# Order of three projections in a recurrence: gate's z ahead of lambda's l, and lambda's evictions and prefix scans one level later

### What is the reference?

```python
xz = jnp.einsum('btd,ed->bte', x, Win)
xi, z = jnp.split(xz, 2, axis=-1)
log_lam = -C * jax.nn.softplus(omega) * jax.nn.sigmoid(jnp.einsum('bti,ji->btj', xi, Wl) + bl)
lam = jnp.exp(log_lam)
v = jnp.einsum('bti,ji->btj', xi, Wv) + bv
h0 = xi[:, 0]
def step(h_prev, inp):
    x_t, v_t, lam_t = inp
    vh = jnp.sum(v_t * h_prev, axis=-1, keepdims=True)
    vv = jnp.sum(v_t * v_t, axis=-1, keepdims=True)
    Qh = h_prev - 2.0 * v_t * (vh / vv)
    h = lam_t * Qh + (1.0 - lam_t) * x_t
    return (h, h)
...
return jnp.einsum('bti,di->btd', jax.nn.silu(z) * h, Wout)
```

### What does the change do?

In TensorE's stream the projections of a pass come as z, l, v where they came as l, z, v, and the waits for the banks follow that order. ScalarE evicts all four z units first, then loads the sigmoid table and evicts unit 0 of l; units 1 and 2 of l come after the eviction of level 0's product, unit 3 after that of level 1. VectorE's prefix scan of chunk n - 1 stands where that of chunk n stood, and the fourth comes after the last level.

```diff
--- before.py
+++ after.py
@@ -178,12 +178,10 @@
             def project(kind, G, par, c, k0=0, k1=KD):
                 if k0 == 0:
                     start = isinstance(G, int) and G == 0
-                    before = {"l": ("x", 1), "z": ("l", 0), "v": ("z", 0), "x": ("v", 0)}
-                    if start:
-                        before.update(l=("z", 0), v=("l", 0))
+                    before = {"z": ("x", 1), "l": ("z", 0), "v": ("l", 0), "x": ("v", 0)}
                     if not (start and kind == "z"):
                         te.wait_ge(ev[before[kind][0]], CT * (G - before[kind][1]) + c + 1)
-                    if kind == ("z" if start else "l") and c == 0:
+                    if kind == "z" and c == 0:
                         te.wait_ge(ld[f"x{par}"], (G - par + 2) * (8 * KD))
                 for k in range(k0, k1):
                     last = multiply(kind, par, c, k)
@@ -295,7 +293,7 @@
                                 project(kind, g + 1, nxt, c, k0, k1)
                         elif do_zl:
                             n = i - 1 - CT
-                            project("lzv"[n // CT], g + 2, par, n % CT, k0, k1)
+                            project("zlv"[n // CT], g + 2, par, n % CT, k0, k1)
 
                 stream(0, P0_AT)
                 if chain:
@@ -425,23 +423,24 @@
                         act.wait_ge(pe["x"], CT * G + c + 1)
                         act.activation(seg(X[nxt], c), bank_view(c), ACT.Copy).then_inc(ev["x"], 1)
                 if do_zl:
+                    table(1, ACT.Silu)
+                    for c in range(CT):
+                        evac_z(g + 2, c)
                     table(0, ACT.Sigmoid)
                     if chain:
                         act.wait_ge(s_h, NCH * (g + 1) + 1)
-                    for c in range(CT):
-                        evac_l(g + 2, par, c)
-                    table(1, ACT.Silu)
-                    for c in range(2):
-                        evac_z(g + 2, c)
+                    evac_l(g + 2, par, 0)
                 before_last = do_vx and not do_zl
                 if before_last:
                     deviation(0)
                 for lv in range(len(LEVELS)):
                     if do_vx:
                         evac_y(G, lv)
-                    if do_zl and lv < 2:
-                        evac_z(g + 2, lv + 2)
+                    if do_zl and lv == 0:
+                        evac_l(g + 2, par, 1)
+                        evac_l(g + 2, par, 2)
                     if do_zl and lv == 1:
+                        evac_l(g + 2, par, 3)
                         table(2, ACT.Exp)
                     if do_zl and lv == 2:
                         evac_v(g + 2, par, 0)
@@ -694,8 +693,8 @@
                     t_start(g + 1, nxt)
 
                 for n in range(NCH):
-                    if do_zl:
-                        prefix(g + 2, par, n)
+                    if do_zl and n > 0:
+                        prefix(g + 2, par, n - 1)
                     if before_last:
                         if n == 0:
                             inverse(0)
@@ -709,6 +708,8 @@
                         if n == NCH - 1:
                             chain_start(g + 1, nxt, 0)
                         level(g + 1, nxt, n)
+                if do_zl:
+                    prefix(g + 2, par, NCH - 1)
                 if before_last:
                     moments(4, 5)
                 if do_chain:
```

### Where does the old version spend its time?

How to read it: one execution, slowest core, us unless ns; L and a number is a source line. 1 busy time by engine, 2 the same in 40 slices (tenths; PEclk the granted TensorE clock), 3 DMA queues, 4 the chain that set the end, 5 groups by cost and what they waited for, 6 DMA issues and landing times. The chain is left out here.

```text
span 706.7 us, 23844 instructions
## 1 busy us (share of the span) xinstructions
PE 581.9 (82%) x10043; PEld 355.9 (50%) x10048; DVE 567.0 (80%) x1781; ACT 342.6 (48%) x768; POOL 14.4 (2%) x26
## 2 busy tenths in 40 slices
PE   5899999998899989999878299898778544657996
PEld 2344444443444444444466177676676332545884
DVE  4047797997979888898988579866989888886995
ACT  1376554645445563654511154454124241756897
POOL 0000000000000000000000140000001000000000
PEclk9999999999999999999999699998558555556999
DMA  9001010100101002000100250002000000000113
GB/s 307 2 1 31 2 31 4 31 3 3 31 3 31 3 3 67 2 31 4 61 3 1 62 139 3 2 3 68 15 5 1 1 2 4 3 4 1 59 62 120
DMA packets 22480, 21.34 MB, mean 30 GB/s; under 512 B 1066, under 2 KB 20837, under 8 KB 22373
## 3 DMA queue, kind: packets, MB, share of 16 engines
q1 hardware_dynamic: 22373, 19.77, 9.1%
HBM read 15.58 MB, written 4.19 MB: 28 GB/s over the span
## 5 line engine op out<-in xcount | busy, mean ns | idle before, releaser
L176 PE MATMUL bank<-x_all 128*128 128x512 f32 x512 | 252.8, 619 | 15.7 <-DMA x_all<-in_x_t 7.6
L176 PEld LDWEIGHTS bank<-x_all 128*128 128x128 f32 x512 | 88.9, 192 | 93.3 <-issue 77.8
L1112 PE MATMUL b_bank<-wout,HG 128*128 128x256 f32 x176 | 45.5, 403 | 13.1 <-PEq L736 12.5
L1112 PEld LDWEIGHTS b_bank<-wout,HG 128*128 128x128 f32 x176 | 33.0, 198 | 19.3 <-issue 12.6
L521 DVE TENSOR_TENSOR_SCAN S<-keep,lam 128x528 f32<-128x528 f32 x32 | 39.9, 1255 | 2.0 <-DVE St L590 1.2
L631 DVE TENSOR_TENSOR_SCAN H<-lam,E 128x528 f32<-128x528 f32 x32 | 40.2, 1258 | 1.1
L1486 PE MATMUL c_bank<-unit,Zd 32*32 32x32 bf16 x616 | 20.8, 193 | 23.6 <-DVE Zd L1717 19.6
L1439 PE MATMUL c_bank<-tri,Zd 32*32 32x32 f32 x1472 | 29.5, 253 | 10.7 <-issue 9.0
L364 ACT ACTIVATE lam<-bank,bias 128x512 f32<-128x512 f32 x32 | 20.1, 693 | 36.8 <-DVE H L631 32.6
L1717 DVE TENSOR_TENSOR_SCAN Zd<-F,Zd 128x65 bf16<-128x65 bf16 x93 | 32.8, 353 | 4.4 <-ACT F L1582 0.8
L1677 DVE TENSOR_TENSOR_SCAN HG<-HG 128x65 f32<-128x65 f32 x92 | 32.6, 354 | 4.5 <-ACT HG L1593 1.1
(11 more groups left out here) (253 smaller groups left out, 1248.2 us busy)
## 6 DMA issues: line engine op xcount, KB each, us to landing
x_all<-in_x_t SPq DMA_DIRECT2D x16, 256.0 KB, 3.0
x_all<-in_x_tok SPq DMA_DIRECT2D x8, 512.0 KB, 5.4
out_y<-x_all SPq DMA_DIRECT2D x8, 512.0 KB, 2.9
HG<-in_wlv_t SPq DMA_DIRECT2D x1, 2048.0 KB, 11.1
x_all<-in_win_t SPq DMA_DIRECT2D x1, 1024.0 KB, 4.9
ctxT<-in_ctx_t SPq DMA_DIRECT2D x1, 616.0 KB, 5.4
HG<-in_win SPq DMA_DIRECT2D x1, 512.0 KB, 6.3
wout<-in_wout_t SPq DMA_DIRECT2D x1, 512.0 KB, 7.4
```

Source lines behind the costliest of these rows:

```text
L176: return te.matmul(PJ[c][:, :], lhs, xT[:, par, k, :, :], start=(k == 0), stop=(k == KD - 1))
L1112: last = te.matmul(PO[n % 2][:, 0:D], token_tile(HG[:, c], i), wout[:, c, :], start=(c == 0), stop=(c == CT - 1))
```

### How fast was the old version?

| | |
|---|---|
| median of 3 runs | 716.39 us (709.47 to 717.11) |
| the profiled execution: its time, its span | 708.78 us, 706.7 us |
| TensorE matmul, VectorE, ScalarE busy | 581.9, 567.0, 342.6 us |
| one stretch of 43 us (254 to 297 us), about one pass: TensorE, VectorE, ScalarE busy | 40.82, 38.29, 22.49 us |
| clock granted to TensorE in that stretch | 1.00 |

### Faster or slower?

Run time went up by 4.6%.

The changed kernel took 745.51 us, the median of 6 runs (739.93 to 748.35), against 712.79 us (706.25 to 717.11, 6 runs) before: slower by a ratio of 1.0464, 95% interval 1.0385 to 1.0542, or 33 us. The profiled execution spans 743.4 us where that of before spans 706.7. Executions of the kernel before spread over some 15 us (706 to 722), so ratios are given with their intervals, and those of the experiments leave out slow runs, which lay over 1.5% above the fastest of their kernel.

What follows compares the result with a forecast made beforehand. The prediction took VectorE to set the recurrence's time, busy some 38 of about 42 us a pass. Its terms, +4.2 us in each of seven passes, made +29 us on 716.4, taken as 742 us for possible overlap, range 730 to 750.

Steps and rivals of the forecast that it cites:

- The scan's wait pushes level 1 by 2.2 us a pass.: Prefix 0, ahead of level 1 on VectorE, waits for lambda unit 3's eviction; level 1 moves from 202.77 to about 205.0.
- The fourth scan stands bare, +1.3 us, and the next pass's U waits for V, +1.1 us.: After level 3: bare scan +1.26 us; ScalarE's 4.5 us before U start only then, against VectorE's 3.4, so U waits +1.1.
- TensorE's stall for the eviction gives back only 0.4 us a pass.: Lambda's eviction no longer stalls TensorE (0.63 us of matmuls idle); VectorE's 0.45 us wait at the gram product mostly goes.
- Levels 2 and 3 keep their pace and carry it on.: In the doubling levels behind level 1: no further delay, the 2.2 us passed on unchanged.
- The forecast's sum: Per pass: -0.4 gram product, +2.2 level 1, +1.3 bare fourth scan, +1.1 U's wait, giving +4.2 us.
- The forecast's way to the other side: Lambda's last unit ready before the scan, only TensorE's stall counts: about 703 us; faster by over 1% had chance 0.04.

### Why the forecast of a slowdown held, and which of its steps missed

The main cause of the 33 us is the wait for lambda's last unit. The first prefix scan needs all four units of lambda, and in the new order unit 3's matmuls run behind level 1's first product, so the scan, and everything that stands behind it on VectorE, waits 2.44 us in each of seven passes. With unit 3 evicted a level earlier, without waiting for its own matmuls, and all else as changed, the kernel took 721.8 us instead of 745.5: 24 of the 33 us. The rest, 9 us, is about what the late prefix scans cost by themselves (10 to 14 us, below).

- **The scan's wait pushes level 1 by 2.2 us a pass.** Right: level 1's reader came 4.20 us after level 0's end, where it came after 2.24, so 2.0 us later; over the seven passes it is 1.9 us.
- **The fourth scan stands bare, +1.3 us, and the next pass's U waits for V, +1.1 us.** Right in mechanism, and each part in size: the scan is bare for 1.18 us (from its start at 227.61 to the gate's at 228.79), and U waits 1.0 us (7.1 us in seven passes). Their sum was too high: from level 3's reader to U it took 7.66 us where it had taken 6.11, so 1.55 and not 2.4 more. With VectorE's scans alone moved, lambda still made first, the kernel took 723.8 us, slower than before by a ratio of 1.0197 (1.0126 to 1.0268), or 10 to 14 us.
- **TensorE's stall for the eviction gives back only 0.4 us a pass.** Right for the wait in front of the gram product, which went from 0.45 us to none in six of seven passes; half of it came back in front of level 0. With z ahead of l in TensorE's stream, but lambda's units evicted without waiting for theirs and the scans at their old places, the time was that of before (713.9 us, ratio 1.0012).
- **"Levels 2 and 3 keep their pace and carry it on."** Wrong; this step failed. They lost 2.0 us a pass (14.1 us in seven). The late scan leaves TensorE without work for 2.0 us, after which its granted clock falls from 1.00 to 0.84 and 0.73 (means of two stretches of 4 us, 0.50 at its lowest), and a pair of matmuls takes 1.70 to 1.85 us instead of 1.12. With 1.9 us of matmuls put into that gap, nothing else touched, the clock stayed at 1.00 in the levels, these waits fell from 22.0 to 8.2 us, and the kernel took 737.4 us instead of 745.5. The forecast counted the wait, and not what the engine does that is made to wait. The Trainium skill (TensorE: Matmul & The Clock Gate, Part 1) says that the array's clock is set by how busy TensorE has been of late; the trace agrees, with the idle 2.0 us ahead of the fall and no fall in the levels where they are filled.
- **What was left out on the other side.** The kernel before had waits of its own at the end of a pass: 3.7 us in all for the chain's product, 1.5 us for U and its neighbour, and 0.3 us in each of six passes between level 3 and the last gate. The bare scan and the wait for V cover part of them, about 0.6 us a pass (1.18 + 1.0 - 1.55).

The terms measured on VectorE, as means of seven passes: -0.2 from U to level 0's reader (gram, less what level 0 took back), +1.9 to level 1's, +2.0 to level 3's, +1.55 to U, together +5.2 us a pass. Seven passes make 37 us, which is what the spans of the two profiled executions differ by (743.4 - 706.7); the medians differ by 33. The forecast's sum was 4.2: it lacked the 2.0 of the clock, had 0.3 too much at level 1 and 0.9 at U, and took 0.2 too much off for the gram. So the total, 742 us against 745.5, was nearer than its steps, and in part by luck: it started from the 716.4 us of three runs, where six runs of the kernel before gave 712.8, so that it forecast 26 us of slowing where 33 were measured.

The forecast's way to the other side (unit 3 ready before the scan, then only TensorE's stall of about 2 us a pass counts, 703 us) did not come about: unit 3 was late in all seven passes. Its price was wrong too. With lambda's units there in time, z ahead of l gave back nothing (713.9 us); VectorE had waited only 0.45 us a pass behind that stall.

How the 24 us of the main cause split between the bare wait and the clock is known less well than their sum: the filled gap gives 6 to 8 us for the clock, the waits in front of levels 2 and 3 nearly 14.

### What carries over to other kernels?

A consumer that needs all parts of a set waits for the last: when the order of producers is changed, look where the last part's matmul and its eviction come to lie among the products that the consumer itself gates, and not where the first part does. Work that filled a wait is not free to move one place down: at its old place the wait stays, and at the new one the work stands bare. Then ask what the engine does that is made to wait; on TensorE an idle time can cost again as a lower clock in the stage behind it, here 2.0 us of waiting a pass.

### What was not expected of the hardware?

The granted clock fell behind gaps of about 2 us in an otherwise dense stream, but not behind every one. Two gaps of the changed kernel, each with a stretch behind it (in each line the stretch, its length, the busy times of TensorE, its weight loads, VectorE, ScalarE and GpSimd, the granted clock, the DMA's share and GB/s):

```profile
180.00:182.40 2.40, 0.47 (x2) 0.00 (x0) 2.33 (x4) 0.49 (x1) 0.00 (x0) 1.00 0.00 0
182.50:186.50 4.00, 4.00 (x30) 1.81 (x34) 2.87 (x4) 4.00 (x8) 0.00 (x0) 1.00 0.02 4
...
216.80:218.80 2.00, 0.05 (x1) 0.00 (x0) 1.91 (x5) 0.74 (x2) 0.00 (x0) 1.00 0.00 0
...
219.80:223.00 3.20, 3.20 (x37) 1.12 (x35) 1.96 (x6) 0.69 (x1) 0.00 (x0) 0.50 0.00 0
```

Behind 2.01 us of idle time (to 182.48) the clock stayed at 1.00; behind 1.99 us (to 218.84) it went to 0.50, in the middle of uninterrupted work, and was back at 1.00 from 223.2 us on. In the kernel with the filled gap it averaged 0.68 over 3 us behind a gap of 1.91 us between two small products, for which the profile shows no releaser. The kernel before has one such fall in its passes too, behind 2.21 us (to 168.00). The loss is not bound to one cause of the gap, its length alone does not tell whether a fall follows, and the cost varied from pass to pass: the waits in front of levels 2 and 3 summed to between 2.3 and 4.6 us in the changed kernel, and to 1.05 us in nearly every pass with the gap filled. What decides it is not shown by these runs.
